# Key-value sums in plain f32 by pairs of heads at four column positions, weights converted on VectorE

**Trace summary.** The page is one execution under the profiler, slowest core; times in us unless marked ns, Lnnn a source line. Parts: engine busy times, 40 slices in busy tenths (PEclk is TensorE's granted clock), DMA queues, the critical chain, the costliest instruction groups (busy, mean ns, idle before and its releaser), DMA issues.

```text
span 1061.7 us, 16029 instructions
## 1 busy us (share of the span) xinstructions
PE 1006.8 (95%) x5361; PEld 616.0 (58%) x5361; DVE 787.7 (74%) x1627; ACT 441.8 (42%) x901; POOL 191.7 (18%) x290
## 2 busy tenths in 40 slices
PE   9988965999999999999999999999999999999995
PEld 8767743557566565656656464555555555646543
DVE  6888899897786959688696959587687868685331
ACT  6556624345444443444443333324343433333231
POOL 1332232030121203012120303121211303010000
PEclk9999978999999999999999999999999999999998
DMA  6111111102111020211102030211111112111011
GB/s 203 45 40 40 60 40 40 40 1 80 21 56 45 0 84 15 79 20 39 40 1 67 14 79 23 56 42 37 59 20 59 20 59 59 19 40 20 20 20 20
DMA packets 16430, 45.74 MB, mean 43 GB/s; under 512 B 3472, under 2 KB 5776, under 8 KB 16400
## 3 DMA queue, kind: packets, MB, share of 16 engines
q1 hardware_dynamic: 14096, 36.97, 10.4%
q0 software_dynamic: 2304, 8.39, 4.9%
HBM read 28.58 MB, written 16.78 MB: 43 GB/s over the span
## 4 chain that ended last, share of the span: by engine, by line
PE 53%; DVE 29%; issue 12%; ACT 4%; DVEq 1%; DMA 0%; ACTq 0%; POOL 0%; POOLq 0%
PE ffp L346 26%; PE yp L346 12%; PE wp L346 12%; DVE att L1007 4%; DVE att L1012 4%; DVE h_lo L904 3%; DVE att L1019 3%; PE acc L346 2%; DVE v_lo L904 2%; DVE ln_stats L909 2%; DVE qsc L998 2%; ACT h_hi L724 1%; DVE kv L958 1%; ACT v_hi L709 1%; DVE ln_a_stats L909 1%
## 5 line engine op out<-in xcount | busy, mean ns | idle before, releaser
L346 PE MATMUL ffp<-h_hi,w 128*128 128x512 f16 x1024 | 388.5, 379 | 1.1 <-DVE h_lo L904 1.1
L346 PE MATMUL ffp<-h_lo,w 128*128 128x512 f16 x1024 | 388.1, 379 | 0.0
L904 DVE SCALAR_TENSOR_TENSOR h_lo<-ffp,h_hi 128x512 f16<-128x512 f32 x192 | 131.1, 686 | 169.9 <-ACT h_hi L724 168.5
L724 ACT ACTIVATE h_hi<-ffp 128x512 f16<-128x512 f32 x192 | 113.8, 593 | 257.3 <-PE ffp L346 257.3
L346 PEld LDWEIGHTS ffp<-h_hi,w 128*128 128x128 f16 x1024 | 100.1, 98 | 125.1 <-issue 10.0
L346 PEld LDWEIGHTS ffp<-h_lo,w 128*128 128x128 f16 x1024 | 100.3, 98 | 117.9 <-issue 5.6
L346 PE MATMUL yp<-w,h_hi 128*128 128x256 f16 x512 | 113.7, 273 | 1.4 <-DVE h_lo L904 0.5
L346 PE MATMUL yp<-w,h_lo 128*128 128x256 f16 x512 | 113.5, 273 | 0.0
L1012 DVE RECIPROCAL att<-att 128x512 f32<-128x512 f32 x32 | 107.3, 3352 | 1.0
L1330 POOL TENSOR_TENSOR qsc<-q_all,pos_rows 64x512 f32<-64x512 f32 x64 | 86.5, 1352 | 117.1 <-PE yp L346 92.3
L1344 POOL DMA_DIRECT2D out<-fo x16 | 14.3, 892 | 484.9 <-ACT fo L730 484.9
(11 more groups left out here) (145 smaller groups left out, 1771.8 us busy)
## 6 DMA issues: line engine op xcount, KB each, us to landing
xa<-x SPq DMA_DIRECT2D x16, 512.0 KB, 3.4
pos_rows<-pos_rows_in SPq DMA_DIRECT2D x16, 512.0 KB, 4.5
x1n<-x SPq DMA_DIRECT2D x16, 512.0 KB, 3.3
out<-x1n SPq DMA_DIRECT2D x16, 512.0 KB, 5.0
out<-fo POOLq DMA_DIRECT2D x16, 512.0 KB, 5.3
h_hi<-k SPq DMA_DIRECT2D x2, 512.0 KB, 6.5
qsc<-wkv_t SPq DMA_DIRECT2D x1, 512.0 KB, 5.6
h_lo<-k SPq DMA_DIRECT2D x1, 512.0 KB, 5.1
```

What stands on the lines that cost most here:

```text
L346: return nc.tensor.matmul(dst, lhs, rhs, start=start, stop=stop)
L724: nc.scalar.activation(dst, hidden_bank(n)[:], ACT.Relu).then_inc(s_hh, 1)
L904: return nc.vector.scalar_tensor_tensor(out=dst, in0=src, scalar=scalar, in1=hi, op0=sign_op, op1=ALU.subtract)
```

**Old kernel.**

| what | us |
|---|---|
| median of 3 runs (lowest to highest) | 1061.93 (1060.97 to 1062.97) |
| profiled execution, its span | 1063.57, 1061.7 |
| PE busy in the span | 1006.8 (95%) |
| VectorE (DVE) busy | 787.7 (74%) |
| ScalarE (ACT) busy | 441.8 (42%) |
| GpSimd (POOL) busy | 191.7 (18%) |

**Computes.**

```python
q = relu(xn @ Wq.T + bq); k = relu(xn @ Wk.T + bk); v = xn @ Wv.T + bv      # 16 heads of 16
q_ = concat([q * sin, q * cos], -1); k_ = concat([k * sin, k * cos], -1)    # by position
kv = einsum('nld,nlm->ndm', k_, v)                                          # sum over 4096 positions
z = 1 / maximum(einsum('nld,nd->nl', q_, k_.sum(axis=1)), 1e-4)
x = x + layernorm((einsum('nld,ndm->nlm', q_, kv) * z) @ Wo.T + bo)
h = relu(s0 * (concat([xn2, -xn2], -1) @ sign(k0))) * 2                     # 512 -> 1024
h = relu(s1 * (h @ sign(k1))) * 2                                           # 1024 -> 1024
x = x + layernorm(s2 * (h @ sign(k2)))                                      # 1024 -> 256
```

**Change tried.**

`sum_kv` multiplies plain f32 values: `relu_k` on VectorE writes `k`, `scale_v` on ScalarE writes `v` times sine and times cosine, and no halves are made. A product takes 32 columns of `k` (two heads) against 66 columns (32 of `v` and one of the scaling, twice) and lands on a fourth of an accumulator's partitions, chosen by `tile_position`. The column that gives the sum of keys comes from a 1.0 kept in `kv`, so GpSimd writes no more scalings. `head_matrices` masks straight from the accumulators, and only the two sums of keys are copied. The four tiles of a block have buffers of their own, and in the first eight blocks the four sums come after the transposes of the next block. The conversion of the feed-forward's weights moves from GpSimd to VectorE, one part in each of six blocks; there the loop of VectorE is unrolled.

```diff
-        kv = sb("kv", [P, 2, 2 * E])
-        k_hi = sb("k_hi", [P, 2, E], F32R)
-        k_lo = sb("k_lo", [P, 2, E], F32R)
-        v_hi = sb("v_hi", [P, 2, KE, 2, VW], F32R)
-        v_lo = sb("v_lo", [P, 2, KE, 2, VW], F32R)
+        kv = sb("kv", [P, T, 2 * NP, VW])
+        k_f = sb("k_f", [P, T, E])
+        v_f = sb("v_f", [P, T, NP, 2, VW])
...
             def sum_kv(a, t):
-                pe.wait_ge(s_lo, (a * T + t + 1) * 3)
-                pe.wait_ge(s_pc, (a * T + t + 1) * 2)
-                b = t % 2
-                for h in range(KE):
-                    m = slice(h * P, (h + 1) * P)
-                    last = passes(acc[h][:, 0:2 * VW], [((k_hi[:, b, m], k_lo[:, b, m]),
-                                  (v_hi[:, b, h].rearrange("p s c -> p (s c)"),
-                                   v_lo[:, b, h].rearrange("p s c -> p (s c)")))], acc_open=True)
+                pe.wait_ge(s_kr, a * T + t + 1)
+                pe.wait_ge(s_vs, (a * T + t + 1) * 2)
+                for u in range(NP):
+                    j = u % (P // PW)
+                    r = slice(j * PW, (j + 1) * PW)
+                    last = nc.tensor.matmul(acc[u // (P // PW)][r, 0:2 * VW], k_f[:, t, u * PW:(u + 1) * PW],
+                                            v_f[:, t, u].rearrange("p s c -> p (s c)"), start=False, stop=False,
+                                            tile_position=(0, j * PW))
                 last.then_inc(s_acc, 1)
...
                 project_q(a)
                 project_kv(a, 2, wide)
-                sum_kv(a, 0)
                 project_kv(a, 3, wide)
-                sum_kv(a, 1)
                 pe.wait_ge(s_q, a * KE + KE)
                 transpose_x(a + 1)
-                sum_kv(a, 2)
-                sum_kv(a, 3)
+                for t in range(T):
+                    sum_kv(a, t)
...
-                nc.vector.tensor_tensor(kv[:, b, :], banks[t % len(banks)][:], bkv_row[:], ALU.add).then_inc(s_kv, 1)
-
-            def split_kv(a, t, pos):
-                b = t % 2
-                dve.wait_ge(s_hi, (a * T + t + 1) * 3)
-                low(k_lo[:, b, :], kv[:, b, 0:E], k_hi[:, b, :].bitcast(F32), ALU.max).then_inc(s_lo, 1)
-                v = kv[:, b, E:2 * E].rearrange("p (h c) -> p h c", h=KE)
-                for s in range(2):
-                    at = pos_cols[:, bass.ds(pos, 1), t, s:s + 1].rearrange("p o s -> p (o s)")
-                    low(v_lo[:, b, :, s, 0:P], v, v_hi[:, b, :, s, 0:P].bitcast(F32), ALU.mult, at
-                        ).then_inc(s_lo, 1)
+                nc.vector.tensor_tensor(kv[:, t, :, 0:PW], banks[t % len(banks)][:].rearrange("p (j c) -> p j c", c=PW),
+                                        bkv_row[:].rearrange("p (j c) -> p j c", c=PW), ALU.add).then_inc(s_kv, 1)
+
+            def relu_k(a, t):
+                if not isinstance(a, int) or a > 0:
+                    dve.wait_ge(s_acc, a * T + t - T + 1)
+                dve.wait_ge(s_kv, a * T + t + 1)
+                nc.vector.tensor_scalar(k_f[:, t].rearrange("p (h c) -> p h c", c=PW), kv[:, t, 0:NP, 0:PW], 0.0, None,
+                                        ALU.max).then_inc(s_kr, 1)
+
+            def w1_part(n):
+                m = slice(n * KF // 4, (n + 1) * KF // 4)
+                nc.vector.tensor_scalar(w1[:, m], k1_u8[:, m], ksc[:, 0:1], ksc[:, 1:2], ALU.mult, ALU.add
+                                        ).then_inc(s_ffw, 1)
...
                 for h in range(KE):
-                    nc.vector.tensor_copy(kv_sum[:, h].rearrange("p s c -> p (s c)"), acc[h][:, 0:2 * VW]
-                                          ).then_inc(s_sum, 1)
-                dve.wait_ge(s_sum, (b + 1) * KE)
+                    nc.vector.tensor_copy(
+                        k_sum[:, h, :, :], acc[h][:, 0:2 * VW].rearrange("p (s c) -> p s c", s=2)[:, :, PW:VW]
+                    ).then_inc(s_sum, 1)
...
-                        nc.vector.tensor_tensor(kvt[dst, g, num], kv_sum[src, h, s, r0:r0 + GW], mask[src, :],
-                                                ALU.mult).then_inc(s_kvt, 1)
-                        nc.vector.tensor_scalar(kvt[dst, g, dn], mask[src, :], kv_sum[src, h, s, P:P + 1], None,
-                                                ALU.mult).then_inc(s_kvt, 1)
+                        own = acc[h][src, s * VW:s * VW + PW].rearrange("p (o c) -> p o c", o=1)
+                        nc.vector.tensor_tensor(
+                            kvt[o0:o0 + GW, g, r0:r0 + GW].rearrange("p (o c) -> p o c", c=PW),
+                            own.to_broadcast([GW, GW // PW, PW]),
+                            mask[src, :].rearrange("p (o c) -> p o c", c=PW), ALU.mult).then_inc(s_kvt, 1)
...
-            with dve.Fori(0, NB - 3) as a:
-                project(a)
-            project(NB - 3, lambda: q_cos(0, 0, (0, 1)))
-            project(NB - 2, lambda: q_cos(0, 0, (2, 3)))
-            project(NB - 1, lambda: q_cos(1, 1, (0, 1)))
+            parts = {1: lambda: w0_half_part(0), 2: lambda: w0_half_part(1), 3: w0_difference,
+                     4: lambda: (w1_part(0), w1_part(1)), 5: lambda: (w1_part(2), w1_part(3)),
+                     6: lambda: (w2_whole(), q_cos(0, 0)), 7: lambda: q_cos(1, 1)}
+            for a in range(NB):
+                project(a, parts.get(a, lambda: None))
...
-            def pos_in_v(a, pos, ts=range(T)):
```

More of the change, by code:

```diff
@@ L55 @@
 GW = E // G
-VW = P + 1
+PW = 2 * HD
+NP = E // PW
+VW = PW + 1
 EPS_DEN = 1e-4
@@ L131, in build @@
         ob = sb("ob", [P, T, E])
-        kv_sum = ob[:].rearrange("p t e -> p (t e)")[:, 0:KE * 2 * VW].rearrange("p (h s c) -> p h s c", h=KE, s=2)
+        k_sum = sb("k_sum", [P, KE, 2, 1])
         x2_hi = sb("x2_hi", [P, KE, CH], F16)
@@ L212, in build @@
         s_kv = sem("kv_biased")
-        s_hi = sem("kv_hi_ready")
-        s_lo = sem("kv_lo_ready")
-        s_pc = sem("pos_in_v")
+        s_kr = sem("k_ready")
+        s_vs = sem("v_scaled")
         s_acc = sem("acc_step_done")
@@ L497, in _ @@
             project_kv(NB, 1, ffp)
-            pe.wait_ge(s_kvt, 1 * 4 * G)
+            pe.wait_ge(s_kvt, 1 * 3 * G)
             attend(0, 0)
@@ L504, in _ @@
             project_q(NB)
-            pe.wait_ge(s_sum, KE)
+            pe.wait_ge(s_kvt, 3 * G)
             open_acc()
@@ L521, in _ @@
             pe.wait_ge(s_kv, NB * T + 3)
-            pe.wait_ge(s_ffw, 4)
+            pe.wait_ge(s_ffw, 6)
             pe.wait_ge(s_x2l, KE)
@@ L658, in _ @@
             both(NB - 3, True)
-            pe.wait_ge(s_kvt, 2 * 4 * G)
+            pe.wait_ge(s_kvt, 2 * 3 * G)
             with pe.Fori(NB - 2, NCH - 2) as f:
@@ L698, in keep_q, with scale_v @@
                                          bias=bq_col[:, h:h + 1]).then_inc(s_q, 1)
-            def split_kv(a, t, pos):
-                b = t % 2
+            def scale_v(a, t, pos):
                 act.wait_ge(s_kv, a * T + t + 1)
-                if t >= 2:
-                    act.wait_ge(s_acc, a * T + t - 1)
-                nc.scalar.activation(k_hi[:, b, :], kv[:, b, 0:E], ACT.Relu).then_inc(s_hi, 1)
-                v = kv[:, b, E:2 * E].rearrange("p (h c) -> p h c", h=KE)
+                if not isinstance(a, int) or a > 0:
+                    act.wait_ge(s_acc, a * T + t - T + 1)
                 for s in range(2):
                     at = pos_cols[:, bass.ds(pos, 1), t, s:s + 1].rearrange("p o s -> p (o s)")
-                    nc.scalar.activation(v_hi[:, b, :, s, 0:P], v, ACT.Copy, scale=at).then_inc(s_hi, 1)
+                    nc.scalar.activation(v_f[:, t, :, s, :], kv[:, t, NP:2 * NP, :], ACT.Copy, scale=at
+                                         ).then_inc(s_vs, 1)
             def split_att(c, k):
@@ L755, in project @@
                 std(ln_a, a + 1)
-                split_kv(a, 0, a)
-                split_kv(a, 1, a)
+                scale_v(a, 0, a)
+                scale_v(a, 1, a)
+                norm_x(a + 1)
                 keep_q(a, a)
-                norm_x(a + 1)
-                split_kv(a, 2, a)
-                split_kv(a, 3, a)
+                scale_v(a, 2, a)
                 split_x(a + 1)
-            with act.Fori(0, NB - 1) as a:
+                scale_v(a, 3, a)
+            project(0)
+            with act.Fori(1, NB) as a:
                 project(a)
-            project(NB - 1)
             act.wait_ge(s_sc, 9)
@@ L773, in _ @@
             norm_x(NB + 1)
-            split_kv(NB, 0, 0)
-            split_kv(NB, 1, 0)
+            scale_v(NB, 0, 0)
+            scale_v(NB, 1, 0)
             split_att(0, 0)
@@ L784, in _ @@
             norm(ln_2, 0, ob, x1n, s_xn2)
-            split_kv(NB, 2, 0)
+            scale_v(NB, 2, 0)
             split_x2(0)
@@ L789, in _ @@
                 hidden(0, n)
-            split_kv(NB, 3, 0)
+            scale_v(NB, 3, 0)
             split_att(1, 0)
@@ L793, in _ @@
             hidden(0, 8)
-            act.wait_ge(s_acc, NB * T + 3)
-            split_kv(NB + 1, 0, 1)
+            scale_v(NB + 1, 0, 1)
```

(174 more changed lines are left out.)

30 lines of the change are left out of this document (2 added, 28 removed).

**Predicted.** VectorE and PE were to bound the early blocks, VectorE the stretch from 134 to 200 us, PE alone the rest. 1062 - 16 - 4 - 4 - 8 = 1030 us, range 1012 to 1065.

**Outcome.** The edit saved 3.4% of the run time.

The kernel after takes 1025.28 us (median; 1024.82 to 1026.82) against 1061.91 us before: the ratio is 0.9657, with a 95% interval of 0.9641 to 0.9674, so 36.6 us less.

A forecast was written before the change was run, and what follows sets the result against it.

The forecast's parts named there:

- the first blocks: Eight blocks of key and value projections, up to 134 us: about 14 us each falls to 12, 16 us less in all.
- the transition: 134 to 200 us, VectorE full: head matrices from 6.6 to 3 us, 4 less; splits and query scaling leaving, some 4 more.
- the later stage: After 200 us, PE 99% busy, only its time counts; shorter sums over the 32 tiles after 134 us give 8 us.
- The stalls on VectorE: 1.84 us subtraction of four numbers, held up while GpSimd works, should go; converted weights cost VectorE 2 to 4 us in six blocks.
- The way to the other side: PE's sums: column positions don't overlap, weight loads show, 1.4 us a tile, ending at 1076 us; slower overall given 0.15.

**Why the prediction was right, and where it was not.**

The forecast of 1030 us (1012 to 1065) was right in its direction and its size: 1025.28 us. Three of its terms were off: the first blocks gained 5.8 us more than forecast, the transition 4.2 us less, and the later stage 3.8 us more. That the sum came so near is in part luck, as the second error cancelled much of the others.

**The main cause.** VectorE and PE set the pace in turn, and the change took work off both. VectorE came first, also where PE looked full, and the change took 1 us a tile off it. With 0.88 us a tile taken off VectorE alone, and PE's six products kept, the kernel before fell by 14.5 us, to 1048.9. With 0.24 us a tile taken off PE alone it fell by 4.2 us, to 1059.3. The short sum on PE is the second cause, and it pays behind the first. From the kernel before with less VectorE work to the kernel after, another 22 us go (ratios of 0.9864 and 0.9657), and PE's busy time falls from 97.1 to 82.1 us in the first blocks and from 365.4 to 360.4 us in the stage with sums. With all eight products at one column position a tile's sum takes 0.96 us in place of 0.37, and the kernel after takes 1056.6 us. With operations like the splits put back on VectorE the kernel after rose to 1072.4 us, above the kernel before, so the short sum did not pay with VectorE that loaded.

The parts run alone don't add up to the 36.6 us: 14.5 for VectorE and 4.2 for PE, both in the kernel before, and about 3 for the conversions and 4 for the new place of the sums, both in the kernel after, make 26. The other 11 us belong to parts together, as the short sum is worth more once VectorE is out of the way, or to parts that were not tried alone: the rest of the short sum, the head matrices (3.2 us less on VectorE), ScalarE's dropped high half of k (0.41 us a tile), buffers for four tiles, GpSimd's dropped scalings. How they share it is not shown.

**The first blocks: 14 us a block to 12, 16 us in all.** Right in the mechanism, too small: they ended 21.8 us earlier. The step that failed is the length of a block before. It was put at 14 us; from the first block's statistics to the eighth's, 14.20 to 118.73 us, a block took 14.9 us on average, and 15.4 to 15.9 in four of them, while GpSimd converted weights. The block after was well estimated: 12.1 us on average, 11.6 to 11.7 in the quiet ones and about 13 in the last two, where VectorE scales queries.

**The stalls on VectorE go with the conversions.** Right. The subtraction of four numbers a partition went from a mean of 1.84 us to 0.43, and with the conversions back on GpSimd it took 1.75 again. It is worth little, though: about 3 us, since the conversions now take 10 us of VectorE itself. The Trainium skill, in "SBUF — State Buffer", section "Who interferes with whom", says that a VectorE operation with two SBUF inputs contends with a GpSimd operation that reads SBUF, for a port pair that one of them holds for a whole instruction. The trace agrees: with the conversions back on GpSimd, a subtraction of four numbers a partition took 3.02 us, and it ended at 70.16 us, as the conversion that ran beside it did at 70.15.

**The transition: 4 us for the head matrices and 4 us more.** The first half was right: on VectorE the head matrices went from 6.6 to 3.4 us, where 3 was forecast, and PE's wait for them from 3.9 to 0.7 us. The second half, 4 us from splits and query scaling that leave VectorE, failed: the whole transition is 3.8 us shorter, so it gave about 0.6. VectorE is busy for 6.0 us less there, but PE's longest wait, for the normed output of the first block, is 11.4 us as it was 11.5, and its wait for an attention result of VectorE grew from 5.8 to 7.2 us. VectorE itself now waits 1.4 us for attention products. Which of these held the chain was not tried apart. With less VectorE work in the kernel before, the transition fell from 50.5 us to 50.0 only.

**The later stage: only PE time counts, 32 x 0.25 = 8 us.** It became 11.8 us shorter, and the premise failed. PE was busy for 98% of it, and the other 6.1 us were mostly waits for VectorE; with less work on VectorE alone the stage fell by 6.7 us. The short sum itself gave less than forecast: from that kernel to the kernel after, PE's busy time there falls from 365.44 to 360.36 us, 5.1 us for 30 tiles, 0.17 us a tile. The eight products take 0.37 us where 0.45 was forecast, but about 0.1 us is lost at each change of shape.

**The way to the other side: no overlap of the column positions, 1.4 us a tile, 1076 us.** This rival did not come about, as the positions overlap. Without overlap a tile takes 0.96 us, near the 0.93 us that the products alone come to at the attention products' rate, so the small weight loads add little. The kernel still ends at 1056.6 us, 0.6% below the kernel before. The rival was priced too high in the tile, and because part of the gain on VectorE stays. Of column tiles the Trainium skill says, in "TensorE: Matmul & The Clock Gate", section "Measured speedup vs the span model", that three of them, with 512 columns, ran 2.38 times as fast. Four give 0.96 / 0.37 = 2.6 times here, with products of 66 columns; no run here uses three.

**What to carry to other kernels.**

A PE share of 98% does not say that PE's work is the limit: price the idle microseconds, and ask which engine ends them, before a gain is counted on PE alone. When two engines take turns in setting the pace, take work off the one that the waits name first; work taken off the other mostly turns into a longer wait (15 us of products dropped gave 4.2), and pays once the first is out of the way. To price a term, measure the length of what is to shrink from one start to the next in the timeline, over all its repeats: the blocks here took 13.6 to 15.9 us, and one figure of 14 was 0.9 us a block short.

**What the runs showed of the hardware that was not expected.**

Eight plain f32 products of 32 by 66 columns run 2.6 times as fast at four column positions as at one (0.37 us against 0.96). The cost beside it is a step about 0.1 us longer before and after a group, which three tiles share when they stand in one group (0.93 us for 48 records in the first blocks).

In the first blocks of the kernel before, PE's clock fell twice. The granted clock was 0.91 of full speed from 40 to 60 us and 0.95 from 100 to 120, and products of 512 columns then started 0.43 us apart in place of 0.23 for 3 to 4 us each time, as at 1.2 GHz and not at 2.4. Each fall came behind a wait of 1.3 us for low halves, the second also behind one of 0.4 us for GpSimd. The length of the wait alone does not decide it: after a wait of the same length at 56.9 us the clock stayed at 1.00 from 60 to 80 us, and in the kernel after it was 1.00 from 20 to 112 us, with waits of 0.74 us in the quiet blocks and one of 1.33 us at 98.3 us. What else it takes is not shown. With VectorE's work put back the clock fell again, to 0.91 from 60 to 80 us and 0.85 from 100 to 131 us.
